# A DLRM tower on one core: the last group's pairs get a buffer of their own and go ahead of the layers of the group in front, and the first lookups of group 1 go between the pairs and transposes of group 0

**Profile.** How to read it: one execution, slowest core, us unless ns; L and a number is a source line. 1 busy time by engine, 2 the same in 40 slices (tenths; PEclk the granted TensorE clock), 3 DMA queues, 4 the chain that set the end, 5 groups by cost and what they waited for, 6 DMA issues and landing times.

```text
span 389.0 us, 15034 instructions
## 1 busy us (share of the span) xinstructions
PE 351.0 (90%) x6304; PEld 326.0 (84%) x6304; DVE 271.9 (70%) x1041; ACT 227.9 (59%) x494; POOL 276.7 (71%) x285
## 2 busy tenths in 40 slices
PE   0758759999899999999899999999999999999488
PEld 0758749998799989998799989998999989998377
DVE  1999985894579827894579837894779747972631
ACT  2468273755658465755657466755668375754523
POOL 4878877777777777777777777777777777773330
PEclk9998987999999999999999999999999999999689
DMA  7966252244131533124122522134222421121000
GB/s 258 381 225 233 82 159 84 54 128 142 51 84 52 167 85 82 52 74 139 56 79 61 165 85 77 52 79 131 57 80 63 145 60 56 53 65 30 6 13 2
DMA packets 20491, 38.39 MB, mean 99 GB/s; under 512 B 7048, under 2 KB 9288, under 8 KB 20424
## 3 DMA queue, kind: packets, MB, share of 16 engines
q0 software_dynamic: 8864, 17.37, 16.0%
q1 hardware_dynamic: 9472, 17.14, 13.4%
q10 hardware_dynamic: 2088, 2.92, 2.3%
HBM read 36.53 MB, written 0.01 MB: 94 GB/s over the span
## 4 chain that ended last, share of the span: by engine, by line
PE 63%; POOL 23%; issue 9%; DMA 3%; ACTq 1%; DVE 1%; ACT 0%
POOL rows L431 23%; PE fill_ps L470 17%; PE fill_ps L471 17%; PE pair_ps L486 10%; PE mlp_ps L498 7%; PE fill_ps L453 5%; PE mlp_ps L518 4%; DMA rows<-tbl_d,ids_sb 2%; ACTq L332 1%; DMA ids_sb<-ids_d 1%; PE mlp_ps L535 1%; DVE work L370 1%; PE fill_ps L509 1%; PE fill_ps L527 0%; PE mlp_ps L527 0%
## 5 line engine op out<-in xcount | busy, mean ns | idle before, releaser
L431 POOL DMA_INDIRECT rows<-tbl_d,ids_sb x264 | 269.3, 1020 | 83.4 <-issue 78.9
L470 PE MATMUL fill_ps<-one_hot,table_hi 128*128 128x256 f32 x760 | 192.7, 293 | 17.4 <-DVE one_hot L723 15.2
L723 DVE TENSOR_SCALAR one_hot<-hot_ids 128x256 fp32r<-128x256 f32 x760 | 184.6, 306 | 33.5 <-PE fill_ps L471 21.8
L471 PE MATMUL fill_ps<-one_hot,table_lo 128*128 128x256 f32 x760 | 187.9, 287 | 0.0
L470 PEld LDWEIGHTS fill_ps<-one_hot,table_hi 128*128 128x128 f32 x760 | 148.7, 196 | 19.0 <-issue 13.3
L471 PEld LDWEIGHTS fill_ps<-one_hot,table_lo 128*128 128x128 f32 x760 | 148.8, 196 | 0.2
L370 ACT COPY work<-pair_ps 26x112 f32<-26x112 f32 (+1 forms) x300 | 71.2, 237 | 63.0 <-PE pair_ps L486 59.7
L370 DVE COPY work<-pair_ps 26x112 f32<-26x112 f32 x212 | 54.9, 259 | 61.3 <-PE pair_ps L486 58.7
L598 ACT COPY et<-fill_ps 128x512 f32<-128x512 f32 (+1 forms) x72 | 76.3, 1187 | 2.7 <-PE fill_ps L453 2.2
L610 ACT COPY et<-fill_ps 128x512 f32<-128x512 f32 (+1 forms) x44 | 50.1, 1185 | 41.3 <-PE fill_ps L471 41.0
L486 PEld LDWEIGHTS pair_ps<-et 128*26 128x26 f32 x4096 | 45.4, 105 | 22.5 <-issue 14.6
(11 more groups left out here) (32 smaller groups left out, 62.3 us busy)
## 6 DMA issues: line engine op xcount, KB each, us to landing
hot_ids<-ids_hot_d SPq DMA_DIRECT2D x34, 256.0 KB, 3.6
rows<-tbl_d,ids_sb POOLq DMA_INDIRECT x264, 2.6
work<-tbl_d SPq DMA_DIRECT2D x5, 640.0 KB, 3.9
work<-tbl_d SPq DMA_DIRECT2D x4, 512.0 KB, 7.4
hot_ids<-ids_hot_d ACTq DMA_DIRECT2D x6, 256.0 KB, 10.0
w_sb<-w_d ACTq DMA_DIRECT2D x5, 256.0 KB
w_sb<-tbl_d SPq DMA_DIRECT2D x1, 640.0 KB, 3.8
w_sb<-tbl_d SPq DMA_DIRECT2D x1, 512.0 KB, 12.2
```

What stands on the lines that cost most here:

```text
L431: nc.gpsimd.indirect_dma_start(out=rows[:, t, c, :], out_offset=None, in_=tables[f], in_offset=bass.IndirectOffsetOnAxis(ap=ids_sb[:, tile ...
L470: nc.tensor.matmul(to, table_hi[:, CHUNK_AT[k] + c, :], hot, start=(c == 0), stop=False)
L471: last = nc.tensor.matmul(to, table_lo[:, CHUNK_AT[k] + c, :], hot, start=False, stop=(c == CHUNKS_OF[k] - 1))
L723: last = nc.vector.tensor_scalar(one_hot[:, (first + c - c0) % ONE_HOT_RING, :], ids, float(c), None, ALU.is_equal)
```

**Old kernel.**

- time, median of 3 runs: 389.95 us (389.15 to 391.17)
- profiled execution: time, span: 390.87 us, 389.0 us
- TensorE matmul busy: 351.0 us (90%)
- GpSimd busy: 276.7 us (71%)
- VectorE busy: 271.9 us (70%)
- ScalarE busy: 227.9 us (59%)
- TensorE busy in 40 to 50 us, granted clock: 7.46 of 10 us, 1.00
- TensorE busy in 50 to 60 us, granted clock: 5.59 of 10 us, 0.78
- TensorE busy in 60 to 70 us, granted clock: 9.88 of 10 us, 0.88
- TensorE's longest waits: one-hots, gathered rows: 15.2 us in 5 waits, 6.2 us in 4 waits

**Reference program.**

```python
e = jnp.stack([tbl_0[ids[:, 0]], tbl_1[ids[:, 1]], ..., tbl_26[ids[:, 26]]], axis=1)   # 2048 x 27 x 128
xactions = jnp.einsum('bfd,bgd->bfg', e, e)
z = xactions[:, _TRIL_I, _TRIL_J]                        # 351 pairs
h = jnp.concatenate([z, dense_ctx], axis=1)              # 367
h = jnp.maximum(h @ W_top1 + b_top1, 0.0)                # 512
h = jnp.maximum(h @ W_top2 + b_top2, 0.0)                # 256
y = h @ W_top3                                           # 2048 x 1
```

**Modification.** The buffer that held the ids of the hot features (`hot_ids`) is, once all one-hots are made, the home of the last group's pairs and `zt`; VectorE clears that `zt` first. With it the last group's pairs don't wait for layer 1 of group 6 to have read `zt`. In the last group all transposes of the second tile now precede the pairs, layer 1 of group 6 is split in halves that stand behind the second and the fourth bank of pairs, and layer 2 of group 6 comes behind these. In group 0 the first lookup of group 1 moves ahead of the transposes of the second tile and the second lookup between them; these two fills use the two PSUM banks of the layers (`mlp_ps`), which are free then, and the ring is numbered without them. `EMPTIED` gives the number at which ScalarE has emptied a fill. The copies of the last pairs are shared out anew between VectorE and ScalarE, and the small DMAs of the last 128 rows are issued by GpSimd and SyncE only, where ScalarE issued six of them before.

```diff
--- before.py
+++ after.py
@@ -81,18 +81,24 @@
     for g in range(GROUPS):
         hot = [("hot", g, j) for j in range(len(hot_fills(g)))]
         cold = [[("cold", g, t, j) for j in range(len(cold_fills(g)))] for t in range(GROUP_TILES)]
+        b = g - 1
         if g == 0:
-            steps += hot[:3] + cold[0] + hot[3:] + [("pairs", g, 0)] + cold[1][:2] + [("pairs", g, 1)] + cold[1][2:]
+            steps += hot[:3] + cold[0] + hot[3:] + [("pairs", g, 0)]
+            first_cold = cold[1]
+            continue
+        if b == 0:
+            steps += [hot[0]] + first_cold[:2] + [("pairs", b, 1), first_cold[2], hot[1]] + first_cold[3:]
+            steps += [("pairs", b, 2), ("pairs", b, 3)]
         else:
-            b = g - 1
-            steps += [hot[0]] + ([("layer3", b - 1)] if b > 0 else [])
-            steps += [("pairs", b, 2), hot[1], ("pairs", b, 3), hot[2]] + cold[0][:2] + [hot[3]] + cold[0][2:4]
-            steps += hot[4:] + cold[0][4:] + [("layer1", b), ("pairs", g, 0)]
-            if g < LAST:
-                steps += cold[1][:2] + [("layer2", b, 0), ("pairs", g, 1)] + cold[1][2:] + [("layer2", b, 1)]
-            else:
-                steps += cold[1][:-1] + [("pairs", g, 1), cold[1][-1], ("pairs", g, 2), ("pairs", g, 3)]
-    return steps + [("layer2", LAST - 1, 0), ("layer2", LAST - 1, 1)]
+            steps += [hot[0], ("layer3", b - 1), ("pairs", b, 2), hot[1], ("pairs", b, 3)]
+        steps += [hot[2]] + cold[0][:2] + [hot[3]] + cold[0][2:4] + hot[4:] + cold[0][4:]
+        if g < LAST:
+            steps += [("layer1", b, 0), ("layer1", b, 1), ("pairs", g, 0)] + cold[1][:2] + [("layer2", b, 0)]
+            steps += [("pairs", g, 1)] + cold[1][2:] + [("layer2", b, 1)]
+        else:
+            steps += cold[1] + [("pairs", g, 0), ("pairs", g, 1), ("layer1", b, 0), ("pairs", g, 2), ("pairs", g, 3)]
+            steps += [("layer1", b, 1), ("layer2", b, 0), ("layer2", b, 1)]
+    return steps
 
 
 STEPS = order()
@@ -107,14 +113,42 @@
 HOT_FILL = numbered("hot")
 COLD_FILL = numbered("cold")
 BANK = numbered("pairs")
+WAITING = [step for step in FILL if step[0] == "hot" and step[1] == 1 and step[2] < 2]
 NEXT_HOT = {a: b for a, b in zip(list(HOT_FILL), list(HOT_FILL)[1:])}
 
 
+def is_early(step):
+
+
+    return step[0] == "hot" and step[1] > 0 and step[2] < 2
+
+
+def emptying():
+
+    found, early = [], []
+    for step in STEPS:
+        if is_early(step):
+            early.append(step)
+        elif step in FILL:
+            found.append(step)
+        elif step[0] == "pairs" and step[2] == PAIR_BANKS - 1:
+            found, early = found + early, []
+    return {step: n for n, step in enumerate(found)}
+
+
+EMPTIED = emptying()
+RING = [step for step in FILL if step not in WAITING]
+
+
+def ring_place(step):
+    return RING.index(step)
+
+
 def strips_of(engine, g, bank):
 
 
     if g == LAST:
-        shares = {"dve": (STRIPS, STRIPS, 0, STRIPS - 1), "act": (0, 0, STRIPS, 1)}
+        shares = {"dve": (3, 1, 2, 2), "act": (1, 3, 2, 2)}
     else:
         shares = {"dve": (2, 2, 0, 2), "act": (2, 2, STRIPS, 2)}
     n = shares[engine][bank]
@@ -211,7 +245,7 @@
 
 def lows_by(engine, t):
 
-    movers = (("sp", "pool"), ("pool", "act", "sp", "pool", "act"))[t]
+    movers = (("sp", "pool"), ("pool", "sp"))[t]
     return [low for n, low in enumerate(ALL_LOWS) if movers[n % len(movers)] == engine]
 
 
@@ -266,8 +300,11 @@
         y_row = sb("y_row", [1, COLS])
 
         work = sb("work", [P, max(SLOTS + K2 + M2, (RAW_SLOTS - 1) * MAX_CHUNKS * DIM // COLS), COLS])
-        pair_cols = work[:, 0:SLOTS, :]
-        low_cols, zt = work[:, 0:LOW_SLOTS, :], work[:, LOW_SLOTS:SLOTS, :]
+
+        spent_ids = hot_ids[:, :, :].rearrange("p s (h c) -> p (s h) c", c=COLS).bitcast(F32)
+        homes_of_pairs = [work[:, 0:SLOTS, :]] * LAST + [spent_ids[:, 0:SLOTS, :]]
+        zt = [home[:, LOW_SLOTS:SLOTS, :] for home in homes_of_pairs]
+        low_cols = [home[:, 0:LOW_SLOTS, :] for home in homes_of_pairs]
         h1, h2 = work[:, SLOTS:SLOTS + K2, :], work[:, SLOTS + K2:SLOTS + K2 + M2, :]
         work_flat = work[:, :, :].rearrange("p a b -> p (a b)")
         raw = [work_flat[:, s * MAX_CHUNKS * DIM:(s + 1) * MAX_CHUNKS * DIM] for s in range(RAW_SLOTS - 1)]
@@ -325,16 +362,19 @@
                 strip, chunk, first = HOMES[low]
                 row = STRIP * strip + first
                 if low == 0:
-                    engine.dma_start(zt[row:row + DENSE, chunk, c0:c1],
+                    engine.dma_start(zt[g][row:row + DENSE, chunk, c0:c1],
                                      dense[:, g * COLS + c0:g * COLS + c1]).then_inc(landed, 16)
                 else:
                     from_row, slot = STRIP * place(low)[0], place(low)[1]
-                    engine.dma_start(zt[row:row + low, chunk, c0:c1],
-                                     low_cols[from_row:from_row + low, slot, c0:c1]).then_inc(landed, 16)
+                    engine.dma_start(zt[g][row:row + low, chunk, c0:c1],
+                                     low_cols[g][from_row:from_row + low, slot, c0:c1]).then_inc(landed, 16)
 
         def gathered(g, t, j):
 
             return 16 * sum(cold_fills(i)[j][1] for i in range(g + 1) if j < len(cold_fills(i)))
+
+        def fill_psum(step):
+            return mlp_ps[WAITING.index(step)] if step in WAITING else fill_ps[ring_place(step) % FILL_RING]
 
         def mlp_psum(m):
             return mlp_ps[m // 2][:, (m % 2) * COLS:(m % 2 + 1) * COLS]
@@ -367,7 +407,7 @@
                     "p (r g) -> p g r", r=BANK_ROWS)
                 at = bank // TILE_BANKS * P + s * STRIP + bank % TILE_BANKS * BANK_ROWS
                 for q in range(STRIPS):
-                    last = copy(pair_cols[STRIP * q:STRIP * q + PAIR_COLS, place(q + 1)[1]:, at:at + BANK_ROWS],
+                    last = copy(homes_of_pairs[g][STRIP * q:STRIP * q + PAIR_COLS, place(q + 1)[1]:, at:at + BANK_ROWS],
                                 frm[:, q::STRIPS, :])
             last.then_inc(moved, 1)
 
@@ -440,9 +480,9 @@
         def _(pe):
             def fill_bank(step):
 
-                n = FILL[step]
-                wait_count(pe, fill_moved, n + 1 - FILL_RING)
-                return fill_ps[n % FILL_RING]
+                if step in RING[FILL_RING:]:
+                    pe.wait_ge(fill_moved, EMPTIED[RING[ring_place(step) - FILL_RING]] + 1)
+                return fill_psum(step)
 
             def transposes(step):
                 _, g, t, j = step
@@ -477,8 +517,8 @@
 
                 t = bank // TILE_BANKS
                 if bank % TILE_BANKS == 0:
-                    pe.wait_ge(fill_moved, 1 + max(FILL["cold", g, t, len(cold_fills(g)) - 1],
-                                                   FILL["hot", g, len(hot_fills(g)) - 1]))
+                    pe.wait_ge(fill_moved, 1 + max(EMPTIED["cold", g, t, len(cold_fills(g)) - 1],
+                                                   EMPTIED["hot", g, len(hot_fills(g)) - 1]))
                 wait_moved(pe, BANK[step] - 1)
                 for r in range(BANK_ROWS):
                     for s in range(STRIPS):
@@ -488,17 +528,18 @@
                             et[:, row, 0:FEATURES - 1], et[:, row, 1:FEATURES], start=True, stop=True)
                 last.then_inc(pair_full, 1)
 
-            def layer1(g):
-                if g == 0:
-                    pe.wait_ge(w_in, 16 * N_W)
-                pe.wait_ge(z_in, (g + 1) * (16 * Z_MOVES))
-                wait_count(pe, y_done, g)
-                for m in range(K2):
+            def layer1(g, half):
+                if half == 0:
+                    if g == 0:
+                        pe.wait_ge(w_in, 16 * N_W)
+                        pe.wait_ge(fill_moved, 1 + max(EMPTIED[step] for step in WAITING))
+                    pe.wait_ge(z_in, (g + 1) * (16 * Z_MOVES))
+                    wait_count(pe, y_done, g)
+                for m in range(half * K2 // 2, (half + 1) * K2 // 2):
                     for c in range(CHUNKS):
-                        last = nc.tensor.matmul(mlp_psum(m), w1_sb[:, c, m * P:(m + 1) * P], zt[:, c, :],
+                        last = nc.tensor.matmul(mlp_psum(m), w1_sb[:, c, m * P:(m + 1) * P], zt[g][:, c, :],
                                                 start=(c == 0), stop=(c == CHUNKS - 1))
-                    if m % 2 == 1:
-                        last.then_inc(h1_full, 1)
+                last.then_inc(h1_full, 1)
 
             def layer1_last(t):
 
@@ -507,7 +548,7 @@
                 for m in range(K2):
                     for c in range(CHUNKS):
                         last = nc.tensor.matmul(h1_last_psum(t, m), w1_sb[:, c, m * P:(m + 1) * P],
-                                                zt[:, c, t * P:(t + 1) * P], start=(c == 0), stop=(c == CHUNKS - 1))
+                                                zt[LAST][:, c, t * P:(t + 1) * P], start=(c == 0), stop=(c == CHUNKS - 1))
                     if m % 2 == 1:
```

(29 more changed lines are left out.)

**Estimate beforehand.** GpSimd's gathers to about 356.7 us, then TensorE's order of work, set the end: 30.8 us of tail gave a span of 387.5, and 3 to 4 us of low clock about 390.5; time 391.0 us, range 386.0 to 394.5.

**Effect.** Run time went up by 0.97%.

| | before | after |
|---|---|---|
| time, median | 390.80 us, 12 runs | 394.08 us, 12 runs |
| ratio, with its 95% interval | | 1.0097 (1.0068 to 1.0125) |
| profiled execution: time, span | 390.87 us, 389.0 us | 399.09 us, 397.3 us |
| TensorE's waits for gathered rows | 6.2 us in 4 | 12.7 us in 6 |
| TensorE's idle time called issue ahead of pairs | 4.9 us in 4 | 7.4 us in 5 |

The change makes the kernel about 1% slower.

The account below looks back on a forecast made before the run.

Parts of the forecast that it names:

- That hole: Last group, after 350.87 us: TensorE, with all last-tile transposes ahead of the pairs, idles 4 us or more for the last rows.
- the engine that paces the tail: GpSimd gathers almost without rest to 355 us, its order and waits unchanged; TensorE's lead survives only until the last gathers.
- The gain of the start: Filling TensorE's hole of some 4.4 us between 50 and 60 us gives a lead up to 5 us, lost at the last gathers.
- the price of the pairs: Last group, after the last rows land: four banks of pairs take 7.4 us, a bank being 1.86 us at full rate.
- the tail behind the last rows: From the last rows' landing to the end of the span: 30.8 us of work, before 3 to 4 us for the clock.
- the landing of the last rows: End of GpSimd's gathers: the last rows are there at about 356.7 us, 2.6 us being the time to landing.
- Layer 1 of the group in front: Layer 1 of group 6, moved behind the last rows' landing, takes 5.2 us in the sum.
- the other terms: Tail: transposes and move 1.8 us, layer 2 about 3.5, last layer 1's first half 2.9, layer 3 0.8, the rest 9.2.
- the low clock: Tail, after the longer hole: a clock of 0.50 for two banks and part of a layer, costing 3 to 4 us.
- One row: Profile row in the tail: a bank needed 1.86 us plus 1.97 of issue, where the clock fell to 0.50.
- One dependence: Tail order: the last transposes and their move, 1.8 us, come first after the rows land, then the four banks of pairs.
- The copies and small DMAs of the last pairs: Tail: the last pairs' copies and moves fit beside layers 1 and 2, so TensorE no longer waits for them.

**Why the prediction missed the size and had the place right.**

**The measured loss is the hole ahead of the last transposes.** The changed kernel took 394.08 us against 390.80, ratio 1.0097. All transposes of the last tile stand ahead of the pairs and layers there, and they need the last of 264 gathers that GpSimd makes one after the other to the end. TensorE stood 3.65 us idle for them, until 359.09 us (4.34 us with the last group alone changed); before the change it did layer 1 of group 6, the group in front (5.18 us), and two banks of pairs in that time and came to these transposes when their rows had long landed. With the first two banks of pairs put ahead of the last transposes, and nothing else altered, the ratio fell to 1.0020 (0.9990 to 1.0049); with the last four gathers left out it fell to 0.9982 (0.9926 to 1.0038), while the kernel before won nothing when the same four were left out (1.0028). The last group's change alone makes the loss (1.0159, 1.0092 to 1.0226).

**That hole was forecast**, with its cause and about its size (4 us or more, 3.65 measured), and so was GpSimd as the engine that paces the tail.

**The gain of the start was forecast to vanish, and it did; its price was not forecast.** With only the start changed TensorE was 2.27 us ahead at 85.42 us, where up to 5 us had been forecast, and waited 2.80 us instead of 0.29 us for rows at 100.39 us. Behind that hole the granted clock was 0.74 in the mean of 100 to 105 us, where it had been 1.00, and the next group's layer 1 came 1.9 us later than before. That kernel took 390.72 us, ratio 1.0038 (1.0005 to 1.0071): a lead that ends in a wait for a slower engine came back as a small loss.

**The step that failed is the price of the pairs.** The forecast took four banks in the last group as 7.4 us, at 1.86 us each, and summed the tail behind the last rows to 30.8 us, with 3 to 4 us more for a low clock. That gave 391.0 us, a change too small to be told, where 394.1 us was measured, a loss. With the last group alone changed the tail took 37.1 us behind the landing of the last rows, some 3 us more than the 34 to 35 us forecast. The rows landed 1.0 us later than forecast, at 357.69 us. The four banks, in two couples of banks next to each other, took 12.0 us (6.90 and 5.05), 4.5 us more than the 7.4. Layer 1 of the group in front took 3.0 us more than at full rate, which is what the forecast had allowed for the clock, and the other terms 1.2 us less. In the whole change's own profile the couples took 7.04 and 5.46 us and the tail 38.2 us.

A part of the pairs' excess is the low clock. The larger part is not: with the last gathers left out the couples took 6.07 and 4.86 us at a clock of 1.00, 3.5 us above the 7.4. In the middle of the kernel before, seven couples made adjacent took 34.2 us where the same banks apart took 26.1 us, and the time rose to 405.52 us (ratio 1.0411). The difference is idle time inside the banks, which the profile calls issue. In the eight profiles it came in 43 pieces, and every one ended 1.2 to 1.7 us after a packet on the DMA queue called instruction had ended: so TensorE ran through the small matmuls faster than its instructions came. From the end of one piece to the end of the next, inside a couple in the tail, were 3.55 to 4.10 us, for 127 or 128 matmuls with their weight loads; the 3.55 us were at a clock of 1.00. This is read from the traces; no run changed the number of instructions.

Most of that price is not new with the change: the four banks of the kernel before took 10.9 us (1.27, 2.07 and, for the last two, 7.61), against 12.0 us with the last group alone changed and 12.5 us in the whole change's profile. But the sum had counted on pairs at 7.4 us to set against the hole, and that gain was not there.

One row misled the forecast. It read 1.86 us for a bank as the full rate, and the 1.86 us with 1.97 us of issue behind it as a bank at half clock. The granted clock of that row was 0.50 already, and the issue time comes at 1.00 too (2.23 us, with the last gathers left out).

**The low clock was forecast for two banks and part of a layer, and lasted longer.** The halves of layer 1 of group 6 took 4.77 and 4.47 us in the changed kernel's profile, against 5.18 us for both at full rate: 4.1 us more. The profiled windows show 1.00 in 355 to 360 us, the stretch of the hole, then 0.54 and 0.50; 0.50 is 1.2 GHz, 1.00 is 2.4 GHz. The Trainium skill's page "TensorE: Matmul & The Clock Gate", Part 1, says that the half rate is the default and that activity lifts it; the traces agree in that both falls (to 0.74 in the start alone, to 0.54 in the tail) come behind idle time of 2.80 and 3.65 us. But with the two banks put in the hole, and so no wait for rows, the halves still took 4.41 and 4.47 us, and with the last gathers left out 2.79 and 4.47 us. So the low clock can't be put down to the hole alone; couples of banks with issue time of 1.1 to 2.7 us in them stand ahead of it there. No run kept TensorE busy through the tail to price the clock by itself.

**One dependence was overlooked.** The forecast let the pairs wait for the last transposes and their move to `et`. The first two banks read the first tile only; they began right behind the transposes. That saved 1.2 us of the sum (0.6 us in place of 1.8, in the changed kernel's profile), and it is what made the repair possible.

**The copies and small DMAs of the last pairs** did fit beside the layers of group 6, as forecast: the second half of the last layer 1 followed on layer 3 with no wait, at 388.00 us.

Open: the kernel with the last group alone changed, at 1.0159 with 4 runs, was slower than the whole change; the intervals overlap, and the starts of these executions differ by about 1.2 us in GpSimd's gathers, so nothing is built on it.

**What to carry to other kernels.**

Before an order is changed, look for what the moved step waits for on the engine that sets its data: work that needs the last result of a busy producer goes last, and independent work (here banks that read the other tile, or a layer of the group in front) goes ahead of it. Time won in front of a wait for a slower engine is lost at that wait, and the hole that it opens can cost clock as well. Price a block of small matmuls by a row in which it stands next to the neighbour that it will have, at a known clock, and not by one between large matmuls. Where such a block shows idle time called issue, look at the DMA queue called instruction: here it ended each piece, and with a lookup's large matmuls between two banks there was none in the middle of the kernel.

**What the runs showed of the hardware.**

- A bank of pairs (128 records of matmuls, 128 x 26 each) between large matmuls took about 1.8 us in the middle of the kernel and 1.27 us at its quickest, in the tail; two banks next to each other took 3.8 to 5.5 us at a granted clock of 1.00 in the middle of the kernel, and 4.86 and 6.07 us in the tail. Most of the difference is idle time that the profile calls issue, in pieces of 0.9 to 2.7 us.
- TensorE's instructions came in packets of 16,384 bytes, one for about 252 matmuls and weight loads, each 0.9 to 1.6 us under way. All 43 pieces of issue time on TensorE in eight profiles ended 1.2 to 1.7 us after such a packet had ended.
- A wait of 2.80 us up to 100.39 us was followed by a granted clock of 0.74 in the mean of 100 to 105 us (0.50 from 103 us on), one of 0.29 us at the same place by 1.00. The clock fell to 0.50 without a wait for rows as well, behind issue time of 1.14 and 2.73 us; behind 1.05 and 2.23 us it stayed at 1.00 through the next half layer.
- GpSimd's gathers went on at 1.02 to 1.03 us in the mean, with about 0.30 us of issue each, in every kernel. With TensorE slowed by 16 us (the seven adjacent couples) the last one started only 1.0 us later than in the kernel before (354.30 against 353.30 us); in the changed kernel's profile it started 3.3 us later (356.58 us), 0.9 us of it at the first gather already.
